# Two MLP norms of a transformer pair: the inverse deviation is multiplied in behind fc1 instead of ahead of it

## The chip, the cores and the metric

One Trainium2 chip, eight cores. Each core works on one image of the batch by itself, and nothing passes between cores. The time is that of the slowest core, in device microseconds (us), as the median of several executions. All times in the text below are read from core 1, the slowest one of the profiled execution. Engines: TensorE (PE), VectorE (DVE), ScalarE (ACT), GpSimd (POOL), and SyncE (SP), which issues the loads.

## The reference

Input x is (8, 16, 16, 192) in float32: 256 tokens of 192 channels per image. Two blocks follow each other, each of the form

```
x = x + attention(layer_norm(x)) @ w_o + b_o
x = x + gelu(layer_norm(x) @ w1 + b1) @ w2 + b2
layer_norm(x) = (x - mean) * (var + 1e-5) ** -0.5 * weight + offset
```

Both have 12 heads, and relative positions for rows and columns are added to the scores. The first has heads of 16 channels in windows of 14 x 14 and an exact gelu, the second heads of 48 channels over the whole image and a tanh gelu. An MLP widens 192 to 768 channels (fc1) and brings them back (fc2). The norms' weights and offsets and all biases are arbitrary numbers, not ones and zeros. The change is about the two norms in front of the MLPs.

## The kernel before, in words

Every engine has one queue, written out by hand at the end of `build`, and executes it in order; engines wait for each other by semaphores. The stages are attention 0 (`a0`), MLP 0 (`m0`), attention 1 (`a1`), MLP 1 (`m1`). The 256 tokens lie as two tiles of 128 partitions (t = 0, 1) by 192 channels; products want them with channels in the partitions. So each norm normalises a tile on VectorE, TensorE transposes it, and the result is split in two parts of fewer bits each (high, `xnH`, by ScalarE; low, `xnL`, by VectorE), because TensorE's fast float32 mode (fp32r) cuts the operands. Weights are split in the same way, and a product is the sum of high x high, low x high and high x low. Channels are cut into c = 0 (128) and c = 1 (the other 64, written twice: 64 partitions hold them for the high part, 64 for the low part).

The norm before (class `Norm`, `dve_run`): VectorE adds the attention's output to tile 0 of x (L530), takes its statistics (L222), the same for tile 1, aggregates (L226), centres both tiles and multiplies them by the weight row (L238). GpSimd computes (var + eps) ** -0.5 per token, one instruction per tile (L231). VectorE then multiplies and adds the offset row (L250, four instructions: two chunks of two tiles). TensorE transposes each into banks 6 and 7 of PSUM (L283). Ahead of that TensorE does some idle products with the identity (`keep_busy`, L275), 6 in front of an MLP and 5 in front of attention 1 (`BUSY`). ScalarE rounds the high parts (L290), VectorE subtracts for the low parts (L294, L297).

fc1 (`six_after_norm`, `five`, L364): six banks of 128 hidden channels by 256 tokens. A first pass of two products per bank needs only the first chunk's high part, a second pass of three products needs the low parts. ScalarE applies gelu from PSUM with the bias (L404), bank after bank, and fc2 (L396) adds up 24 products of 192 columns. VectorE adds the output to x (L410), with fc2's bias already added by GpSimd (`pool_xbias`, L414).

Around MLP 0 the engines also prepare attention 1, in this order:
- ScalarE: high part of the key weights (L1178), wait for the end of attention 0, high part of Q's weights (L1181; its memory was used by attention 0), the norm's high parts, high part of V's weights (L1184), a table load and the six gelus, tables of relative positions (L1151).
- GpSimd: the norm's powers, `pool_xbias`, low part of Q's weights (L1116), low part of V's weights (L1118), the powers of attention 1's norm (L231).
- VectorE: the norm, two memsets of tables (L1229), low part of the key weights (L1231), then the add of MLP 0's output, which is already part of attention 1's norm.
Around MLP 1 there is no such work.

Of the kernel before, what the change touches and what calls it, by code (L numbers as in the profile page):

```python
# [13 lines left out]
F32 = mybir.dt.float32  # L14
F32R = mybir.dt.float32r
# [5 lines left out]
BUSY = ((0, 0), (6, 0), (5, 0), (6, 0))  # L21
P = 128
# [7 lines left out]
NORMS = 4  # L30
# [34 lines left out]
def pack_columns():  # L65
    at = 0
    for name, n in (("ident", P), ("lnw", 2), ("lnb", 2), ("qb0", PAIRS), ("qb0_low", PAIRS), ("kb0", PAIRS),
                    ("kb0_low", PAIRS), ("low16", 1), ("low32", 1), ("low64", 1), ("minus_one_row", 1), ("q_head", 2),
                    ("rel_head", 2),
                    ("tab0h", 2 * WS - 1), ("tab0w", 2 * WS - 1), ("qb1", PAIRS), ("kb1", PAIRS), ("fc1b0", NM),  # L70
# [21 lines left out]
def build(nc, a, out):  # L92
    with ExitStack() as ctx:
# [38 lines left out]
        ln_rows = sb("ln_rows", [P, NORMS - 1, 2, C])  # L132
        centred = sb("centred", [P, NT, C])
        xhat = sb("xhat", [P, NT, 2 * P])
        xnH = sb("xnH", [P, 2, T], F32R)
        xnL = sb("xnL", [P, 2, T], F32R)
# [48 lines left out]
        eps_group = sem("eps_group")  # L185
        table0_zeroed = sem("table0_zeroed")
# [23 lines left out]
        class Norm:  # L210
# [22 lines left out]
            def row(self, i):  # L233
                return ln_rows[:, self.l - 1, i, :]
# [52 lines left out]
            def act_high(self, act):  # L287
                for c in range(2):
                    act.wait_ge(self.xt[c], 1)
                    nc.scalar.copy(xnH[:, c, :], bank[6 + c][:, 0:T]).then_inc(self.high[c], 1)  # L290

            def dve_low(self, dve):
                dve.wait_ge(self.high[0], 1)
                nc.vector.tensor_tensor(xnL[:, 0, :], bank[6][:, 0:T], xnH[:, 0, :].bitcast(F32), ALU.subtract).then_inc(self.low, 1)  # L294

                dve.wait_ge(self.high[1], 1)
                nc.vector.scalar_tensor_tensor(xnL[:, 1, :], xnH[:, 1, :].bitcast(F32), pcol("low64"), bank[7][:, 0:T],  # L297
                                               ALU.mult, ALU.add).then_inc(self.low, 1)

        class FirstNorm(Norm):  # L300
# [31 lines left out]
            def act_high(self, act):  # L332
                w, b = pcol("lnw"), pcol("lnb")
                act.wait_ge(self.xt[0], 1)
                nc.scalar.activation(xnH[:, 0, :], bank[6][:, 0:T], ACT.Identity, scale=w, bias=b).then_inc(self.high[0], 1)  # L335
                nc.scalar.activation(xnT[:, 0, :], bank[6][:, 0:T], ACT.Identity, scale=w, bias=b).then_inc(self.whole[0], 1)

            def dve_high(self, dve):
                w, b = pcol("lnw", 1), pcol("lnb", 1)
                dve.wait_ge(self.xt[1], 1)  # L340
                nc.vector.tensor_scalar(xnH[:, 1, :], bank[7][:, 0:T], w, b, ALU.mult, ALU.add).then_inc(self.high[1], 1)
                nc.vector.tensor_scalar(xnT[:, 1, :], bank[7][:, 0:T], w, b, ALU.mult, ALU.add).then_inc(self.whole[1], 1)

            def dve_low(self, dve):
                dve.wait_ge(self.high[0], 1)
                dve.wait_ge(self.whole[0], 1)
                nc.vector.tensor_tensor(xnL[:, 0, :], xnT[:, 0, :], xnH[:, 0, :].bitcast(F32), ALU.subtract).then_inc(self.low, 1)

            def dve_low_second(self, dve):
                dve.wait_ge(self.high[1], 1)  # L350
                dve.wait_ge(self.whole[1], 1)
                nc.vector.scalar_tensor_tensor(xnL[:, 1, :], xnH[:, 1, :].bitcast(F32), pcol("low64"), xnT[:, 1, :],
# [14 lines left out]
        def six_after_norm(pe, norm, weights, done, second_weights=lambda pe: None):  # L367
# [999 lines left out]
```

## Time and profile before

| | us |
|---|---|
| median of 3 runs (lowest, highest) | 121.43 (121.35, 121.92) |
| the profiled execution's own time | 122.61 |
| its span on core 1, first to last instruction | 120.8 |
| spans of all cores | 118.8 to 120.8 |

| engine | busy us | share of the span |
|---|---|---|
| TensorE, matmuls | 103.0 | 85% |
| TensorE, weight loads | 86.7 | 72% |
| VectorE | 82.0 | 68% |
| ScalarE | 78.3 | 65% |
| GpSimd | 65.3 | 54% |

The profile's page shows each engine's busy time, but busy shares are averages over stages. The chain of waits follows the last instruction back to what released it, step by step, so it names the work that sets the end. A timeline shows one engine's instructions in order, each with its start, its duration and, in brackets, how long the engine was idle before it and what ended that. Neighbouring instructions of one kind are merged there ("x4"). An instruction may start before the one ahead of it has left the pipeline, so starts are often closer than durations. A float32 product of TensorE that isn't fp32r is two instructions.

### The profile page before, as it was taken

Reading aid. Unit: us, or ns where it says so; the run is one execution under the profiler, and the core shown is the slowest. Engines: PE = TensorE matmul, PEld = TensorE weight load, DVE = VectorE, ACT = ScalarE, POOL = GpSimd, SP = SyncE. Lnnn points to the kernel's source line nnn. Section 1 sums busy time; section 2 is a strip of 40 time slices with the busy share of each in tenths; the row PEclk is TensorE's granted clock in tenths of the full one; section 3 lists DMA queues with packets and bytes.
Section 4 is the critical chain, followed back from the end, with each engine's and each line's share of the span. In section 5 each row is a group of like instructions: output and inputs, shape, how many; then the busy total and the mean of one; then the engine's idle time right before and its main releaser. Section 6 shows DMA issues by size and latency. Waiting matters only on the chain.

```text
span 120.8 us, 2459 instructions; the slowest of 8 cores (118.8 to 120.8 us)
## 1 busy us (share of the span) xinstructions
PE 103.0 (85%) x885; PEld 86.7 (72%) x885; DVE 82.0 (68%) x207; ACT 78.3 (65%) x202; POOL 65.3 (54%) x88
## 2 busy tenths in 40 slices
PE   0026999968787989799999999959999999999991
PEld 0016989857565867587997988859869777696990
DVE  5629784789678767578959296999677674667002
ACT  3447999995978588737990397989587481004800
POOL 8300639937958457136997079965676464024000
DMA  3999996998600000000000000000000000000001
GB/s 98 155 309 310 328 343 110 282 342 200 256 0 0 5 0 0 5 0 3 0 0 0 5 0 3 0 5 0 0 3 5 0 0 0 0 0 5 0 0 65
DMA packets 3020, 8.57 MB, mean 71 GB/s; under 512 B 320, under 2 KB 1600, under 8 KB 3008
## 3 DMA queue, kind: packets, MB, share of 16 engines
q1 hardware_dynamic: 3008, 8.42, 23.7%
q8 instruction: 7, 0.11, 0.4%
q14 instruction: 5, 0.04, 0.1%
HBM read 8.22 MB, written 0.20 MB: 70 GB/s over the span
## 4 chain that ended last, share of the span: by engine, by line
PE 57%; ACT 19%; DVE 9%; DMA 5%; POOL 3%; issue 3%; SPq 1%; DVEq 0%; ACTq 0%
PE bank L364 10%; ACT rel_part L646 8%; PE bank L396 6%; PE bank L275 6%; DMA wqkv<-in_wqkv 5%; PE bank L965 5%; PE bank L523 5%; PE bank L950 5%; PE bank L761 4%; PE bank L936 4%; PE bank L943 3%; PE bank L283 3%; ACT Q1W L991 2%; ACT QK_part L819 2%; PE bank L778 2%
## 5 line engine op out<-in xcount | busy, mean ns | idle before, releaser
L508 POOL TENSOR_TENSOR probs<-probs,rsum 112x448 f32<-112x448 f32 (+2 forms) x30 | 25.0, 846 | 13.5 <-DVE rsum L971 7.9
L467 ACT ACTIVATE probs<-bank,nmax 112x224 f32<-112x224 f32 (+1 forms) x48 | 21.6, 469 | 4.3 <-DVE nmax L454 4.3
L454 DVE TENSOR_REDUCE nmax<-bank 112x2 f32<-112x448 f32 (+2 forms) x30 | 17.5, 599 | 2.7 <-PE bank L943 2.5
L653 DVE TENSOR_TENSOR rel<-bank,rel_part 64x384 fp32r<-64x384 f32 x16 | 8.9, 556 | 4.0 <-ACT rel_part L646 3.6
L290 ACT CAST xnH<-bank 128x256 fp32r<-128x256 f32 x6 | 2.2, 374 | 13.3 <-PE bank L283 13.2
L646 ACT ACTIVATE rel_part<-bank,pack 64x384 fp32r<-64x384 f32 x16 | 10.0, 626 | 0.9 <-PE bank L621 0.6
L467 ACT ACTIVATION_READ_ACCUMULATOR probs<-bank,nmax 112x1 f32 (+1 forms) x48 | 10.2, 213 | 0.0
L488 ACT COPY PT<-bank 112x448 f32<-112x448 f32 (+1 forms) x10 | 5.6, 557 | 7.1 <-PE bank L950 4.3
L231 POOL TENSOR_TENSOR lnrs<-lnag,mhalf 128x1 f32<-128x1 f32 x6 | 3.5, 590 | 11.7 <-DVE lnag L226 11.6
L283 PE MATMUL bank<-pack,xhat 128*128 128x128 f32 x16 | 4.5, 357 | 5.8 <-DVE xhat L313 5.8
L488 DVE COPY PT<-bank 128x512 f32<-128x512 f32 (+1 forms) x14 | 9.0, 651 | 0.3 <-PE bank L761 0.2
L283 PEld LDWEIGHTS bank<-pack,xhat 128*128 128x128 f32 x16 | 2.4, 149 | 8.2 <-issue 5.7
L396 PE MATMUL bank<-fc,hT 128*128 128x192 f32 x48 | 8.1, 326 | 0.0
L1105 POOL TENSOR_TENSOR fc_low<-fc,fc_high 128x384 fp32r<-128x384 f32 x8 | 7.8, 1011 | 0.0
L275 PE MATMUL bank<-pack 128*128 128x256 f32 x34 | 7.8, 379 | 0.0
L396 PEld LDWEIGHTS bank<-fc,hT 128*128 128x128 f32 x48 | 7.8, 190 | 0.0
L1038 POOL TENSOR_TENSOR Q1L<-Q1W,Q1H 128x256 fp32r<-128x256 f32 x6 | 5.0, 858 | 4.5 <-DVE Q1H L995 4.5
L364 PE MATMUL bank<-xnH,w0qk_high 128*128 128x256 f32 x12 | 4.5, 375 | 3.1 <-ACT xnH L335 3.1
L761 PE MATMUL bank<-pack,probs 112*112 112x112 f32 x48 | 6.3, 264 | 0.9 <-DVE PTR L488 0.6
L275 PEld LDWEIGHTS bank<-pack 128*128 128x128 f32 x34 | 6.4, 190 | 0.7
L516 DVE TENSOR_SCALAR AO<-bank,pack 128x256 f32<-128x256 f32 x9 | 4.3, 481 | 3.6 <-PE bank L965 2.8
L410 DVE TENSOR_TENSOR x<-bank,xbias 128x192 f32<-128x192 f32 x4 | 1.4, 354 | 7.9 <-PE bank L396 7.9
(172 smaller groups left out, 325.2 us busy)
## 6 DMA issues: line engine op xcount, KB each, us to landing
fc<-in_fc SPq DMA_DIRECT2D x2, 768.0 KB, 14.5
fc<-in_fc SPq DMA_DIRECT2D x2, 576.0 KB, 19.5
wk<-in_wk SPq DMA_DIRECT2D x1, 768.0 KB, 11.3
wq<-in_wq SPq DMA_DIRECT2D x1, 768.0 KB, 12.9
hot_whole<-in_hot SPq DMA_DIRECT2D x1, 672.0 KB, 7.2
wqkv<-in_wqkv SPq DMA_DIRECT2D x3, 192.0 KB, 6.1
wv<-in_wv SPq DMA_DIRECT2D x1, 576.0 KB, 14.2
wo<-in_wo SPq DMA_DIRECT2D x1, 576.0 KB, 20.1
```

Of the source, the lines that this page charges most:

```text
L275: nc.tensor.matmul(to[:, 0:T], ident, pack[:, 0:T], start=True, stop=True)
L283: mm = nc.tensor.transpose(bank[6 + c][:, t * P:(t + 1) * P], xhat[:, t, c * P:(c + 1) * P], ident)
L364: mm = nc.tensor.matmul(dst, lhsT, rhs, start=(i == 0), stop=(i == 4))
L396: mm = nc.tensor.matmul(bank[6 + t][:, 0:C], hT[:, m, t * P:(t + 1) * P], fc2[self.l][:, m, :], start=(m == 0), stop=(m == NM - 1))
L454: nc.vector.tensor_reduce(nmax[0:view.shape[0], u % RING, 0:view.shape[1]], view, AX.X, ALU.max, negate=True)\
L467: nc.scalar.activation(probs[u % PROBS][0:rows, t, 0:cols], view[:, t, :], ACT.Exp, bias=nmax[0:rows, u % RING, t:t + 1], accum_out=esum[0 ...
L488: copy(*self.pt_views(u)).then_inc(self.pt[self.pt_engine(u)], 1)
L508: nc.gpsimd.tensor_tensor(view, view, scale.broadcast_to(list(view.shape)), ALU.mult).then_inc(self.scaled, 1)
L646: nc.scalar.activation(dst, src, ACT.Identity, scale=pcol("low16", rows=rows), bias=bias).then_inc(self.rel_part, 1)
L653: nc.vector.tensor_tensor(dst, src, part, ALU.subtract).then_inc(self.rel_mix, 1)
L761: mm = nc.tensor.transpose(ptb[0:QT, kc * NMAIN + t * QT:kc * NMAIN + (t + 1) * QT], pb[0:QT, t, kc * QT:(kc + 1) * QT], ident[0:QT, 0:QT])
L1105: nc.gpsimd.tensor_tensor(fc1_low[l][:, c, cols], fc1[l][:, c, cols], fc1_high[l][:, c, cols].bitcast(F32), ALU.subtract).then_inc(fc1_low ...
```

## The change

In both MLP norms the rows are only centred ahead of the transposition, with the mean taken from a sum that the residual add writes out beside its result (`accum_out`). The norm's weight, now a column per channel, is applied by ScalarE as the scale of the high part, and by VectorE in the low part. Statistics come behind the centring. The inverse deviation is one GpSimd instruction for both tiles; between fc1's two passes TensorE transposes it, broadcast over 128 columns, into bank 6, VectorE copies it to SBUF (`token_scale`), and once a bank of fc1 is done VectorE multiplies it by that into `hT`. The offset's product with fc1 can't be scaled so: the offset is two extra columns behind the 256 tokens (`LNB`), and VectorE adds its column of the result to fc1's bias (`fc1_bias`); gelu reads `hT` and that bias. GpSimd writes these extra columns once per MLP, in five small instructions. In ScalarE's queue MLP 0's high parts go ahead of Q's weights, and V's weights behind the gelus. Six idle products become two. The norm rows in memory shrink from three pairs to one, the constants grow by ten columns. Attention 1's norm keeps the old form, with 5 idle products.

```diff
-BUSY = ((0, 0), (6, 0), (5, 0), (6, 0))
+BUSY = ((0, 0), (2, 0), (5, 0), (2, 0))
...
+        offset_part = sb("offset_part", [P, LNB])
+        token_scale = sb("token_scale", [P, T])
+        lnsum = sb("lnsum", [P, NT])
+        ln_rows = sb("ln_rows", [P, 2, C])
...
+        class ScaledLaterNorm(Norm):
+            def __init__(self, l, ready):
+                super().__init__(l, ready)
+                self.scales = sem(f"ln{l}_scales")
+            def column(self, name, i=0):
+                return pcol(f"{name}{self.l}", i)
+            def dve_centred(self, dve, c, t):
+                if c == 0:
+                    s, v = self.ready(t)
+                    dve.wait_ge(s, v)
+                src = x[:, t, 0:P] if c == 0 else x[:, t, P:].unsqueeze(1).broadcast_to([P, 2, CB])
+                dst = xhat[:, t, 0:P] if c == 0 else xhat[:, t, P:].rearrange("p (a c) -> p a c", a=2)
+                total = lnsum[:, t:t + 1] if c == 0 else lnsum[:, t:t + 1].unsqueeze(2)
+                nc.vector.scalar_tensor_tensor(dst, total.broadcast_to(list(dst.shape)), -1.0 / C, src, ALU.mult, ALU.add)\
+                  .then_inc(self.xhat, 1)
+            def xhat_before(self, c, t):
+                return NT * c + t
+            def dve_run(self, dve, add):
+                for t in range(NT):
+                    add(dve, t)
+                for c in range(2):
+                    for t in range(NT):
+                        self.dve_centred(dve, c, t)
+                for t in range(NT):
+                    self.dve_stats(dve, t)
+                for t in range(NT):
+                    self.dve_aggregate(dve, t)
+                self.dve_low(dve)
+            def pool_rstd(self, pool):
+                pool.wait_ge(self.mean, NT)
+                nc.gpsimd.tensor_tensor(lnrs[:], lnag[:, :, 1], mhalf[:].broadcast_to([P, NT]), ALU.pow).then_inc(self.rstd, 1)
+            def pool_offset_columns(self, pool):
+                for c in range(2):
+                    nc.gpsimd.tensor_copy(xnH[:, c, T:], self.column("lnb", c).broadcast_to([P, LNB])).then_inc(offset_high, 1)
+            def pool_offset_low(self, pool, before):
+                pool.wait_ge(offset_high, before + 2)
+                nc.gpsimd.tensor_tensor(xnL[:, 0, T:], self.column("lnb").broadcast_to([P, LNB]), xnH[:, 0, T:].bitcast(F32),
+                                        ALU.subtract).then_inc(offset_low, 1)
+                nc.gpsimd.tensor_tensor(offset_part[:], xnH[:, 1, T:].bitcast(F32), pcol("low64").broadcast_to([P, LNB]), ALU.mult)\
+                  .then_inc(offset_high, 1)
+                pool.wait_ge(offset_high, before + 3)
+                nc.gpsimd.tensor_tensor(xnL[:, 1, T:], offset_part[:], self.column("lnb", 1).broadcast_to([P, LNB]), ALU.add)\
+                  .then_inc(offset_low, 1)
+            def act_high(self, act):
+                for c, scale in enumerate((self.column("lnw"), self.column("masked_w"))):
+                    act.wait_ge(self.xt[c], 1)
+                    nc.scalar.activation(xnH[:, c, 0:T], bank[6 + c][:, 0:T], ACT.Identity, scale=scale).then_inc(self.high[c], 1)
+            def dve_low(self, dve):
+                for c in range(2):
+                    dve.wait_ge(self.high[c], 1)
+                    nc.vector.scalar_tensor_tensor(xnL[:, c, 0:T], bank[6 + c][:, 0:T], self.column("lnw", c),
+                                                   xnH[:, c, 0:T].bitcast(F32), ALU.mult, ALU.subtract).then_inc(self.low, 1)
+            def pe_scales(self, pe):
+                pe.wait_ge(self.rstd, 1)
+                for t in range(NT):
+                    mm = nc.tensor.transpose(bank[6][:, t * P:(t + 1) * P], lnrs[:, t:t + 1].broadcast_to([P, P]), ident)
+                mm.then_inc(self.scales, 1)
+        def six_after_norm(pe, norm, weights, done, second_weights=lambda pe: None, width=T, between=lambda pe: None):
 
             pe.wait_ge(norm.high[0], 1)
             for m in range(6):
-                five(bank[m][:, 0:T], *weights(m), xnH, xnL, slice(0, T), "x", slice(0, 2))
+                five(bank[m][:, 0:width], *weights(m), xnH, xnL, slice(0, width), "x", slice(0, 2))
             second_weights(pe)
             pe.wait_ge(norm.low, 2)
+            between(pe)
             for m in range(6):
-                five(bank[m][:, 0:T], *weights(m), xnH, xnL, slice(0, T), "x", slice(2, 5)).then_inc(done, 1)
+                five(bank[m][:, 0:width], *weights(m), xnH, xnL, slice(0, width), "x", slice(2, 5)).then_inc(done, 1)
 
 
         class Mlp:
             def __init__(self, l, func, ready, done):
                 self.l, self.func, self.done = l, func, done
-                self.norm = Norm(2 * l + 1, ready)
+                self.norm = ScaledLaterNorm(2 * l + 1, ready)
                 self.ready = ready
                 self.h, self.g = sem(f"m{l}_h"), sem(f"m{l}_g")
+                self.scaled = sem(f"m{l}_scaled")
                 self.y = [sem(f"m{l}_y{t}") for t in range(NT)]
 
             def pe(self, pe):
                 self.norm.pe_transpose(pe)
                 high, low = fc1_high[self.l], fc1_low[self.l]
                 pe.wait_ge(fc1_low_done[self.l], 4)
+                pe.wait_ge(offset_low, 2 * (self.l + 1))
+                six_after_norm(pe, self.norm, lambda m: tuple((lambda c, w=w: w[:, c, m * P:(m + 1) * P]) for w in (high, low)), self.h,
+                               width=T + LNB, between=self.norm.pe_scales)
 
...
+            def dve_scale(self, dve):
+                dve.wait_ge(self.norm.scales, 1)
+                nc.vector.tensor_copy(token_scale[:], bank[6][:, 0:T]).then_inc(self.norm.scales, 1)
+                dve.wait_ge(self.norm.scales, 2)
+                for m in range(NM):
+                    dve.wait_ge(self.h, m + 1)
+                    nc.vector.tensor_tensor(fc1_bias[:, self.l, m:m + 1], bank[m][:, T:T + 1], pcol(f"fc1b{self.l}", m), ALU.add)\
+                      .then_inc(self.scaled, 1)
+                    nc.vector.tensor_tensor(hT[:, m, :], bank[m][:, 0:T], token_scale[:], ALU.mult).then_inc(self.scaled, 1)
             def act_gelu(self, act):
                 for m in range(NM):
-                    act.wait_ge(self.h, m + 1)
-                    nc.scalar.activation(hT[:, m, :], bank[m][:, 0:T], self.func, bias=pcol(f"fc1b{self.l}", m))\
-                      .then_inc(self.g, 1)
+                    act.wait_ge(self.scaled, 2 * (m + 1))
+                    nc.scalar.activation(hT[:, m, :], hT[:, m, :], self.func, bias=fc1_bias[:, self.l, m:m + 1]).then_inc(self.g, 1)
...
-                nc.vector.tensor_tensor(x[:, t, :], Y_BANK[:, t * C:(t + 1) * C], x[:, t, :], ALU.add).then_inc(self.done, 1)
+                nc.vector.scalar_tensor_tensor(x[:, t, :], Y_BANK[:, t * C:(t + 1) * C], 1.0, x[:, t, :], ALU.mult, ALU.add,
+                                               accum_out=lnsum[:, t:t + 1]).then_inc(self.done, 1)
...
             a0.norm.pool_rstd(pool)
+            pool.wait_ge(ld["pack"], 16)
+            m0.norm.pool_offset_columns(pool)
+            m0.norm.pool_offset_low(pool, 0)
...
             nc.gpsimd.memset(V1[:, :, :, D1:], 0.0).then_inc(zeros_done, 1)
+            m1.norm.pool_offset_columns(pool)
+            m1.norm.pool_offset_low(pool, 3)
...
             nc.scalar.activation(wk1_high[:], wk1[:], ACT.Copy, scale=float(D1 ** -0.5)).then_inc(w1_high_done["k"], 1)
+            m0.norm.act_high(act)
             act.wait_ge(ld["wq1"], 16)
             act.wait_ge(done[0], NT)
             nc.scalar.copy(wq1_high[:], wq1[:]).then_inc(w1_high_done["q"], 1)
-            m0.norm.act_high(act)
+            m0.act_gelu(act)
             act.wait_ge(ld["wv1"], 16)
             nc.scalar.copy(wv1_high[:], wv1[:]).then_inc(w1_high_done["v"], 1)
-            m0.act_gelu(act)
             tables(rel1_table, ("tab1h", "tab1w"), HALF, H, 0, table1_done, table1_zeroed)
...
             m0.norm.dve_run(dve, a0.dve_add)
+            m0.dve_scale(dve)
             for t in rel1_table:
                 nc.vector.memset(t[:], 0.0).then_inc(table1_zeroed, 1)
...
             m1.norm.dve_run(dve, a1.dve_add)
+            m1.dve_scale(dve)
             for t in range(NT):
                 m1.dve_add(dve, t)
...
-    ln_rows = [i[n] for n in ("L0_conv_norm2_w", "L0_conv_norm2_b", "L1_conv_ln1_scale", "L1_conv_ln1_offset",
-                              "L1_conv_ln2_scale", "L1_conv_ln2_offset")]
+    ln_rows = [i[n] for n in ("L1_conv_ln1_scale", "L1_conv_ln1_offset")]
+    for n, w, b in (("1", "L0_conv_norm2_w", "L0_conv_norm2_b"), ("3", "L1_conv_ln2_scale", "L1_conv_ln2_offset")):
+        pack[:, PACK["lnw" + n]] = second_chunk_twice(i[w][:, None])[:, :, 0]
+        pack[:, PACK["lnb" + n]] = second_chunk_twice(i[b][:, None])[:, :, 0]
+        pack[CB:, PACK["masked_w" + n]] = i[w][P:, None]
```

## Rows read from the trace of the kernel before

**Rows 1.** Chain of waits, first MLP: start us, us, work.
```profile
52.07 2.59 PE bank L275 x12
...
55.84 3.79 PE bank L364 x30
59.63 3.90 PE bank L396 x24
63.53 2.16 PE bank L275 x10
65.69 1.02 PE bank L283 x4
```

**Rows 2.** Timeline of VectorE, first MLP: start us, us, engine, line, operation, idle before.
```profile
52.11 0.36 DVE L530 TENSOR_TENSOR x<-bank,x 128x192 f32<-128x192 f32 x1 [1.01 <-PE bank L523]
...
52.77 0.34 DVE L530 TENSOR_TENSOR x<-bank,x 128x192 f32<-128x192 f32 x1
53.03 0.18 DVE L226 BATCH_NORM_AGGREGATE lnag<-lnst 128x2 f32<-128x9 f32 x1
...
54.29 1.14 DVE L250 SCALAR_TENSOR_TENSOR xhat<-centred,lnrs,ln_rows 128x128 f32<-128x128 f32 x4
...
56.90 0.91 DVE L1229 MEMSET rel_table_h<- 128x1024 f32 x1 [0.16 <-issue]
57.98 0.91 DVE L1229 MEMSET rel_table_w<- 128x1024 f32 x1 [0.16 <-issue]
58.81 2.83 DVE L1231 SCALAR_TENSOR_TENSOR wk_low<-wk,wk_high 128x1536 fp32r<-128x1536 f32 x1
62.99 0.36 DVE L410 TENSOR_TENSOR x<-bank,xbias 128x192 f32<-128x192 f32 x1 [1.35 <-PE bank L396]
```

**Rows 3.** Timeline of ScalarE, first MLP.
```profile
53.20 1.47 ACT L1181 CAST wq_high<-wq 128x1536 fp32r<-128x1536 f32 x1 [2.64 <-DVE x L530]
...
56.12 1.16 ACT L1184 CAST wv_high<-wv 128x1152 fp32r<-128x1152 f32 x1
57.30 1.28 ACT L404 ACT_TABLE_LOAD   x1
58.59 2.31 ACT L404 ACTIVATE hT<-bank,pack 128x256 f32<-128x256 f32 x6
```

**Rows 4.** Timeline of GpSimd, first MLP and the norm behind it.
```profile
56.48 3.55 POOL L1116 TENSOR_TENSOR wq_low<-wq,wq_high 128x1536 fp32r<-128x1536 f32 x1
59.96 4.17 POOL L1118 TENSOR_TENSOR wv_low<-wv,wv_high 128x1152 fp32r<-128x1152 f32 x1
64.18 1.16 POOL L231 TENSOR_TENSOR lnrs<-lnag,mhalf 128x1 f32<-128x1 f32 x2
...
70.19 3.33 POOL L1038 TENSOR_TENSOR Q1L<-Q1W,Q1H 128x256 fp32r<-128x256 f32 x4 [4.47 <-DVE Q1H L995]
```

**Rows 5.** Groups by shape: busy us, mean ns of one, idle before.
```profile
L971 DVE RECIPROCAL rsum<-esum 128x2 f32<-128x2 f32 x12 | 1.9, 158 | 1.9 <-ACT probs L467 1.9
...
L294 DVE TENSOR_TENSOR xnL<-bank,xnH 128x256 fp32r<-128x256 f32 x3 | 1.3, 425 | 1.0 <-ACT xnH L290 1.0
...
L290 ACT CAST xnH<-bank 128x256 fp32r<-128x256 f32 x6 | 2.2, 374 | 13.3 <-PE bank L283 13.2
...
L335 ACT ACTIVATE xnH<-bank,pack 128x256 fp32r<-128x256 f32 x1 | 0.6, 560 | 0.0
...
L1105 POOL TENSOR_TENSOR fc_low<-fc,fc_high 128x384 fp32r<-128x384 f32 x8 | 7.8, 1011 | 0.0
...
L322 POOL TENSOR_TENSOR lnrs<-lnag,mhalf 128x2 f32<-128x2 f32 x1 | 0.7, 715 | 1.1 <-DVE lnag L226 1.1
```

**Rows 6.** Timeline of VectorE and GpSimd, 12 to 15 us.
```profile
12.41 1.82 DVE L1214 TENSOR_TENSOR w0qk_low<-wqkv,w0qk_high 128x768 fp32r<-128x768 f32 x2
...
12.99 2.11 POOL L1094 TENSOR_TENSOR w0v_low<-wqkv,w0v_high 128x384 fp32r<-128x384 f32 x1 [7.75 <-ACT w0v_high L1164]
```

**Rows 7.** Stretch from 10.00 us: busy us (instructions) by engine, granted clock, DMA.
```profile
10.00:14.20 4.20, 4.20 (x19) 4.20 (x20) 4.20 (x8) 3.54 (x7) 1.21 (x1) 1.00 1.03 321
```

More of the change, by code:

```diff
@@ L29 @@
 EPS = 1e-5
-NORMS = 4
+LNB = 2
 STATS = 6
@@ L185, in build @@
         eps_group = sem("eps_group")
+        offset_high, offset_low = sem("offset_high"), sem("offset_low")
         table0_zeroed = sem("table0_zeroed")
@@ L289, in act_high @@
                     act.wait_ge(self.xt[c], 1)
-                    nc.scalar.copy(xnH[:, c, :], bank[6 + c][:, 0:T]).then_inc(self.high[c], 1)
+                    nc.scalar.copy(xnH[:, c, 0:T], bank[6 + c][:, 0:T]).then_inc(self.high[c], 1)
             def dve_low(self, dve):
                 dve.wait_ge(self.high[0], 1)
-                nc.vector.tensor_tensor(xnL[:, 0, :], bank[6][:, 0:T], xnH[:, 0, :].bitcast(F32), ALU.subtract).then_inc(self.low, 1)
+                nc.vector.tensor_tensor(xnL[:, 0, 0:T], bank[6][:, 0:T], xnH[:, 0, 0:T].bitcast(F32), ALU.subtract).then_inc(self.low, 1)
                 dve.wait_ge(self.high[1], 1)
-                nc.vector.scalar_tensor_tensor(xnL[:, 1, :], xnH[:, 1, :].bitcast(F32), pcol("low64"), bank[7][:, 0:T],
+                nc.vector.scalar_tensor_tensor(xnL[:, 1, 0:T], xnH[:, 1, 0:T].bitcast(F32), pcol("low64"), bank[7][:, 0:T],
                                                ALU.mult, ALU.add).then_inc(self.low, 1)
@@ L334, in act_high @@
                 act.wait_ge(self.xt[0], 1)
-                nc.scalar.activation(xnH[:, 0, :], bank[6][:, 0:T], ACT.Identity, scale=w, bias=b).then_inc(self.high[0], 1)
+                nc.scalar.activation(xnH[:, 0, 0:T], bank[6][:, 0:T], ACT.Identity, scale=w, bias=b).then_inc(self.high[0], 1)
                 nc.scalar.activation(xnT[:, 0, :], bank[6][:, 0:T], ACT.Identity, scale=w, bias=b).then_inc(self.whole[0], 1)
@@ L340, in dve_high @@
                 dve.wait_ge(self.xt[1], 1)
-                nc.vector.tensor_scalar(xnH[:, 1, :], bank[7][:, 0:T], w, b, ALU.mult, ALU.add).then_inc(self.high[1], 1)
+                nc.vector.tensor_scalar(xnH[:, 1, 0:T], bank[7][:, 0:T], w, b, ALU.mult, ALU.add).then_inc(self.high[1], 1)
                 nc.vector.tensor_scalar(xnT[:, 1, :], bank[7][:, 0:T], w, b, ALU.mult, ALU.add).then_inc(self.whole[1], 1)
@@ L346, in dve_low @@
                 dve.wait_ge(self.whole[0], 1)
-                nc.vector.tensor_tensor(xnL[:, 0, :], xnT[:, 0, :], xnH[:, 0, :].bitcast(F32), ALU.subtract).then_inc(self.low, 1)
+                nc.vector.tensor_tensor(xnL[:, 0, 0:T], xnT[:, 0, :], xnH[:, 0, 0:T].bitcast(F32), ALU.subtract).then_inc(self.low, 1)
             def dve_low_second(self, dve):
@@ L365, in five @@
             return mm
-        def six_after_norm(pe, norm, weights, done, second_weights=lambda pe: None):
+        class ScaledLaterNorm(Norm):
[55 more added lines that the diff above has]
+                mm.then_inc(self.scales, 1)
@@ L389, in pe @@
                 pe.wait_ge(fc1_low_done[self.l], 4)
-                six_after_norm(pe, self.norm, lambda m: tuple((lambda c, w=w: w[:, c, m * P:(m + 1) * P]) for w in (high, low)), self.h)
+                pe.wait_ge(offset_low, 2 * (self.l + 1))
+                six_after_norm(pe, self.norm, lambda m: tuple((lambda c, w=w: w[:, c, m * P:(m + 1) * P]) for w in (high, low)), self.h,
+                               width=T + LNB, between=self.norm.pe_scales)
                 pe.wait_ge(ld[f"fc2_{self.l}"], 32)
@@ L871, in pool_gathers @@
                 pool.wait_ge(gathers_zeroed, 3)
-                for i, src in enumerate((xnH[:, 0:1, :], xnL[:, 0:1, :], xnL[:, 1:2, :])):
+                for i, src in enumerate((xnH[:, 0:1, 0:T], xnL[:, 0:1, 0:T], xnL[:, 1:2, 0:T])):
                     gather(xr[:, i:i + 1, :], src, self.xgath)
```

13 lines of the change are left out of this document (7 added, 6 removed).

## The prediction

> **What bounds the kernel now.** The page's first part comes first: no engine is busy throughout, the tensor engine nearest with 85% (the table of the profile before). So not the busy shares but the order of waits decides, and the chain of waits is read next, at the two MLPs [rows 1]. The reader sees one pattern twice: six idle products to keep the tensor engine warm (2.59 us), four transposes, thirty fc1 matmuls (3.79 us), twenty-four fc2 instructions (3.90 us). While the idle products run, the real work is VectorE's: residual adds, statistics, centring, and a wait for GpSimd's two powers, until the fourth normalised piece ends at 54.29 + 1.14 = 55.43 us [rows 2]. Behind the first MLP comes the second attention's norm, whose first step is the add at 62.99 us. Then the queues of the other three engines around the first MLP were read one by one [rows 2 to 4]. VectorE does two memsets and the low part of the key weights between the norm and that add, and had 1.35 us left over; GpSimd had nothing left: its wv_low ends at 59.96 + 4.17 = 64.13 us and the next power starts at 64.18 us.
>
> **Norm of an MLP.** Removed: two centrings, and the wait for two powers. The weight goes to ScalarE's scale and the offset to two extra columns. VectorE now does add, add, four centred pieces. An add starts .26 us before the next instruction (52.77 to 53.03 us). Each add also writes out its sum, which this trace doesn't show on VectorE: from nothing to one more small instruction of .16 us (the reciprocal, [rows 5]); I take .10, between the ends. Centring starts at 52.11 + 2 x .36 = 52.83 us and takes 1.14 us as the four pieces did, to 53.97 us: 1.46 us earlier.
> The Trainium skill (VectorE: DVE Perf Modes, section "Two Vector instructions with no wait between them") holds that an op that writes out its accumulator is two instructions; by that the readout lies at the upper part of the bounds, and centring starts up to .12 us later. No row here shows it.
> ScalarE's first high part gets a scale: .56 us where the cast took .37 [rows 5]. The second piece is done at 53.44 (.27 behind the first, .34 long) and transposed .38 later (between the fourth piece's end at 55.43 and fc1's start at 55.84 lie a transpose and the hand-over); the high part then takes until 54.43: fc1 starts at 54.46 us instead of 55.84, 1.38 us earlier. Four products of .43 us each fewer cost nothing, since two still end at 52.93 us, where the first piece appears at 53.2.
>
> **Statistics behind the centring.** Two statistics and two aggregates (.27, .27, .12, .19) end at 54.74 us, GpSimd's one power of two columns takes .71 [rows 5]: 55.5 us. The two low parts (about .4 apart) end at 55.6. Twelve first-pass matmuls at 3.79 / 30 = .126 us end at 54.46 + 1.51 = 55.97 us and cover both by .4 us; without that cover the excess would stand on the path.
>
> **Two transposes of the scale.** They are new and in the tensor engine's line. Lower bound: two times 128 columns at the idle products' pace, .43 us; upper: half of the four transposes of 1.02 us plus a wait, .56. I take .50. The two extra columns of 256 add under 1%: .03 us. The second pass ends at 55.97 + .53 + 2.28 = 58.78 us, against 59.63: .85 us earlier (.5 to 1.1 by the bounds).
>
> **The multiplications.** VectorE copies the scale (256 columns, .43 us like the subtraction in [rows 5]) to 57.0 us. Then for each of six banks a one-column add (between .08 and .16, nearest the reciprocal: .12) and a product of 256 columns (.425 long, .34 to the next): .46 us. The sixth ends at 57.0 + .12 + 5 x .46 + .43 = 59.8 us. fc2 takes .65 us per bank from 58.78 us and asks for the sixth result at 61.7; gelu, .4 to .5 us long [rows 3], gives it at 60.3. The first gelu waits for the weight copy (1.47) and the table load (1.28) behind the high parts, 57.65 us, and ends before 58.78. So fc2 covers the loop by over 1 us and stays as long as it is. The second MLP has nothing else in these queues: it keeps the .85 us.
>
> **What is pushed behind it in the first MLP.** This decides. VectorE was free of the norm at 56.74 us; now at 59.8. Queued behind: memset at 59.96, memset 1.08 later, wk_low .83 later, at 61.87 us [rows 2], and only behind it the add of the MLP's output, though that output is there at 62.99 - .85 = 62.1 us. On ScalarE the split of V's weights stood ahead of the gelus; it now starts behind the sixth, .37 us after that one's start at 59.83, and its 1.16 us end at 61.4 us [rows 3]. GpSimd then starts wv_low at 61.4 us, .45 us before VectorE reaches wk_low.
> The rows show that these two don't run side by side. wk_low was issued at 58.81 us while GpSimd's wq_low ran to 60.03, and ended at 61.64: 1.61 us behind it, where two instructions of half its size took 1.82 [rows 2, 4, 6]. wv_low was issued at 59.96 and ended 2.49 us after wk_low. Earlier the same: w0v_low took 2.11 us beside two VectorE subtractions with both inputs in SBUF, and the same size takes 1.01 us otherwise [rows 5, 6]. So: wv_low 61.4 to 64.0 us (2.49, or 3.55 x 1152 / 1536 = 2.66: I take 2.6), wk_low then 1.6 us to 65.6 us, the add at 65.65 us instead of 62.99: 2.65 us later. From there the norm, Q and all of the attention are as before and move with it. GpSimd is free, so its power is no longer late.
> The Trainium skill (SBUF — State Buffer, section "Who interferes with whom") says that whoever issues first gets the shared ports for the whole instruction, and that a VectorE memset here takes none. By that the order GpSimd first is certain, given the two starts; the trace agrees for wq_low against wk_low, but in the w0v_low case the second VectorE instruction (after 13.3 us) went ahead of a GpSimd one waiting since 12.99.
>
> **Nothing.** The five small offset instructions on GpSimd stand once where it idles for 7.8 us ahead of w0v_low, and once in the 4.5 us before Q's low parts (the waits in [rows 4, 6]); even at the .58 us of a one-column power each they fit, and with the cover gone they would cost up to 2.9 us. The constant block grows by ten columns; the norm rows, the last load, shrink to a third.
>
> **Sum.** 2.65 - .85 = 1.8 us more. The profiled execution took 122.61 us, 1.8 more than its span of 120.8: it becomes 124.4. It lies 1.2 us above the median of the runs, 121.43; with the same difference the median becomes 123.2 us.
>
> **Rivals.**
> *The clock falls* (20%). fc2 ends at 62.7 us, the five idle products at 64.8, and the transposes start at 65.69 + 2.65 = 68.3 us: 3.5 us with nothing on the tensor engine, where the chain before has no gap at this place [rows 1]. For: at 10.0 to 14.2 us, behind an idle stretch, 19 matmuls took 4.20 us, .22 each against .126 [rows 1, 7], the pace of the 1.2 GHz level (the view prints a granted clock of 1.00 there, so durations must be read). Against: no row shows a fall from the full clock. Nineteen matmuls of the Q stage would cost 19 x .095 = 1.8 us; with a little hidden behind ScalarE, 1.6: 124.8 us. The Trainium skill (TensorE: Matmul & The Clock Gate, "The HAM clock gate") says the clock halves after idling; by it this rival is likely rather than possible.
> *VectorE wins the ports* (14%): if the loop is .08 us per bank shorter or the gelus late, wk_low runs 61.8 to 63.5 us and the add is .5 us late, but wv_low ends at 66.2 and the power starts 2.0 us late: net +1.2, 122.6 us.
> *No exclusion* (12%): both run side by side; the add .55 us late, wv_low at 64.0 in time for the power: net -.3, 121.1 us. Against it speak the three cases in [rows 2, 4, 6].
> *Not slower: VectorE's queue holds nothing up* (10%). It decides at 62.1 us: if wk_low is done by then, the output's add starts when it is there, and the first MLP loses nothing; but GpSimd's wv_low still runs to 64.0 us, so the power starts only .2 us earlier than at 64.18: net -.2 - .85 = -1.05, 120.4 us. It needs banks at .36 us each (fc1's own pace, the one-column add free) and no holding. For: fc1 delivers a bank each .36. Against: the 3.65 us of memsets and wk_low behind 59.2 us at best give 62.9.
>
> **How the numbers follow.** The forecast has 44%; its own range is 122.4 to 124.0 (gain .5 to 1.1 each, loss 2.2 to 3.0). Slower: 44 + 20 + 14 = 78%; within 0.5% (what a measurement here can just tell from no change, .6 us): 12%; faster: 10%. The range goes from the no-exclusion case to the clock case and leaves out the fast rival.
>
> **What would show it.** Right: fc1 starting 2.35 us behind the first add (now 3.73), fc1 30 + 2 transposes to its end in 4.3 us, wk_low some 3.7 us long and starting after wv_low, the add right behind it, and over 2.5 us more between fc2's end and the Q stage; the last stretch from the second attention's end .85 us shorter. Wrong: wk_low of 1.6 us, VectorE waiting for fc2 in front of the output's add, Q matmuls .21 apart, or a power that the first pass doesn't cover.

## The result: 123.1 us, 0.8% slower, by another path than the forecast's

| | before | after |
|---|---|---|
| median of 5 runs, us | 121.81 | 123.14 |
| ratio after / before, 95% interval | | 1.0081 (1.0044 to 1.0117) |
| the profiled execution's own time, us | 122.61 | 123.14 |
| its span (slowest core), us | 120.8 (core 1) | 121.4 (core 7) |

One of the five executions after, 129.8 us, was in the chip's slower state: it is in the median of 123.14 but not in the ratio, and the median of the other four is 122.87. The forecast was 123.2 us. The time fits, the way to it doesn't: two of the rivals came true together, each MLP gained more than forecast, and the errors nearly cancel. The list of cores was flat before (1.000, one core 0.998); after the change it reads:

```profile
core 0: 120.1 us, clock 0.985
core 1: 119.5 us, clock 0.999
...
core 7: 121.4 us, clock 0.972
```

Core 1 keeps its clock, seven cores don't. In three others of the five executions 7, 6 and 3 cores fell. Starts differ by core by up to 2 us with the load of attention 0's weights (4.18 to 6.08 us long before), so stages are compared from the attention's first residual add. The table is worked out from the timelines of both profiled executions (start of the first matmul of a stage minus start of that add), in us; the end is that of the last add of MLP 1's output, behind which only the stores follow:

| from the first add to | before, all cores | after, core 1 | after, core 7 | forecast |
|---|---|---|---|---|
| first fc1 matmul | 3.74 | 2.09 | 2.08 | 2.35 |
| first fc2 product (its row starts before the chain's) | 7.37 | 5.97 | 5.97 | 6.5 |
| VectorE's add of the MLP's output | 10.88 | 10.62 | 10.63 | 13.5 |
| first matmul of the Q stage | 14.69 | 15.79 | 15.94 | 17.3 |
| from there to attention 1's end | 40.1 | 39.94 | 41.94 | 40.1 |
| from there to the end (second MLP) | 11.88 | 10.50 | 10.50 | 11.0 |
| sum | 66.6 to 66.7 | 66.2 | 68.4 | 68.4 |

So on a core whose clock stays, the change is .4 us faster: +1.10 to the Q stage, -.1 in attention 1, -1.39 in the second MLP. The first MLP won its 1.40 us as well (7.37 to 5.97), but they are inside the +1.10: between fc2's start and the Q stage 2.5 us were lost. Core 7 adds 2.0 us in attention 1's Q stage and .15 ahead of it.

The chain of waits after, from that add (core 7: start us, us, work; it answers to [rows 1]):

```profile
50.90 0.64 DVE x L627 x4
51.54 0.22 DVE xhat L393
...
51.80 0.54 PE bank L289 x2
...
52.37 0.42 ACT xnH L435
...
55.92 2.51 ACT hT L502 x6
58.43 1.05 ACT wv_high L1288
...
59.55 4.53 POOL wv_low L1219
64.08 1.18 POOL lnrs L237 x2
...
65.76 1.00 PE bank L289 x3
...
66.84 7.87 PE bank L370 x45
...
112.54 0.22 PE bank L447 x2
112.76 2.15 PE bank L370 x18
114.91 3.92 PE bank L483 x24
```

The reader sees three things. GpSimd stands on the path with wv_low and its powers, and ahead of it ScalarE with its queue up to V's high part, where TensorE's fc2 and idle products stood. Forty-five matmuls ahead of the tables take 7.87 us, .17 each, where fc1 has .12. And the scale's two transposes (L447) cost .22 us. VectorE's timeline around the first MLP (core 7, answering [rows 2]) and GpSimd's ([rows 4]) say why:

```profile
51.18 0.08 DVE L627 DVE_READ_ACCUMULATOR x<-bank,x 128x1 f32 x1
...
51.46 0.89 DVE L393 SCALAR_TENSOR_TENSOR xhat<-lnsum,x 128x128 f32<-128x128 f32 x4
...
55.79 0.15 DVE L495 TENSOR_TENSOR fc_bias<-bank,pack 128x1 f32<-128x1 f32 x1
55.85 0.41 DVE L497 TENSOR_TENSOR hT<-bank,token_scale 128x256 f32<-128x256 f32 x1
56.18 0.15 DVE L495 TENSOR_TENSOR fc_bias<-bank,pack 128x1 f32<-128x1 f32 x1
...
59.92 1.69 DVE L1335 SCALAR_TENSOR_TENSOR wk_low<-wk,wk_high 128x1536 fp32r<-128x1536 f32 x1
61.53 0.34 DVE L507 TENSOR_TENSOR x<-bank,xbias 128x192 f32<-128x192 f32 x1
...
63.06 1.56 DVE L244 SCALAR_TENSOR_TENSOR centred<-x,lnag,ln_rows 128x192 f32<-128x192 f32 x2
64.83 0.35 DVE L256 SCALAR_TENSOR_TENSOR xhat<-centred,lnrs,ln_rows 128x128 f32<-128x128 f32 x1 [0.20 <-POOL lnrs L237]
```

```profile
59.55 4.53 POOL L1219 TENSOR_TENSOR wv_low<-wv,wv_high 128x1152 fp32r<-128x1152 f32 x1 [1.20 <-ACT wv_high L1288]
64.05 1.20 POOL L237 TENSOR_TENSOR lnrs<-lnag,mhalf 128x1 f32<-128x1 f32 x2
```

wk_low takes 1.69 us, not the forecast 3.7: it isn't held. wv_low, which began .37 us earlier and takes 2.63 us unheld (below), is: it ends 2.47 us after wk_low's end, as before the change. Then it holds the two centrings (1.56 us instead of the .73 of the row below, from the kernel before) and delays the powers to 64.05 us, though the statistics were ready .9 us earlier (at 63.15).

```profile
64.54 0.73 DVE L238 SCALAR_TENSOR_TENSOR centred<-x,lnag,ln_rows 128x192 f32<-128x192 f32 x2
```

TensorE meanwhile (core 7; the brackets are its idle time):

```profile
52.98 0.36 PE L370 MATMUL bank<-xnH,fc_high 128*128 128x258 f32 x1 [0.25 <-ACT xnH L435]
...
60.77 2.32 PE L281 MATMUL bank<-pack 128*128 128x256 f32 x10
65.23 1.53 PE L289 MATMUL bank<-pack,xhat 128*128 128x128 f32 x4 [2.14 <-DVE xhat L256]
```

And its clock by stretches (the number ahead of the last two is the granted clock; core 7):

```profile
63.00:65.30 2.30, 0.16 (x2) 0.07 (x1) 1.98 (x4) 0.00 (x0) 2.30 (x4) 0.97 0.00 0
65.30:67.00 1.70, 1.57 (x5) 0.85 (x6) 1.15 (x4) 0.57 (x2) 1.25 (x6) 0.50 0.00 0
67.00:70.00 3.00, 3.00 (x15) 3.00 (x16) 0.64 (x2) 0.17 (x1) 0.00 (x0) 0.50 0.03 8
70.00:73.00 3.00, 3.00 (x19) 3.00 (x19) 1.45 (x3) 2.58 (x5) 1.25 (x2) 0.67 0.00 0
```

Behind 2.14 us without work the clock is at its lower level, 1.2 GHz, for over 6 us. The last row's .67 is a mean: from 72 us on it is 1.00 again. Fifteen instructions fit in 3 us, where core 1 has twenty-six at the full clock.

### The profile page after: what moved, and what is told of

The parts are those of the page before. It is cut to its first block, busy times and chain, and to the rows that moved or that the text cites. A ratio compares the mean times of both kernels' runs of the same rounds, so it can differ in the third digit from the quotient of the medians.

```text
span 121.4 us, 2467 instructions; the slowest of 8 cores (119.5 to 121.4 us)
## 1 busy us (share of the span) xinstructions
PE 102.6 (85%) x873; PEld 87.0 (72%) x873; DVE 85.2 (70%) x233; ACT 79.1 (65%) x202; POOL 66.4 (55%) x96
## 4 chain that ended last, share of the span: by engine, by line
PE 49%; ACT 23%; DVE 10%; POOL 8%; DMA 4%; issue 3%; SPq 1%; DVEq 0%; ACTq 0%
PE bank L370 12%; ACT rel_part L744 8%; PE bank L1063 5%; PE bank L620 5%; PE bank L1048 5%; PE bank L859 4%; DMA wqkv<-in_wqkv 4%; PE bank L1034 4%; POOL wv_low L1219 4%; PE bank L1041 3%; PE bank L483 3%; ACT QK_part L917 2%; PE bank L876 2%; ACT hT L502 2%; ACT w0qk_high L1261 2%
## 5 line engine op out<-in xcount | busy, mean ns | idle before, releaser
L413 POOL TENSOR_TENSOR lnrs<-lnag,mhalf 128x2 f32<-128x2 f32 x2 | 1.4, 711 | 13.8 <-DVE lnag L232 13.8
L435 ACT ACTIVATE xnH<-bank,pack 128x256 fp32r<-128x256 f32 x4 | 1.8, 475 | 10.6 <-PE bank L289 10.6
L1048 PE MATMUL bank<-pack,probs 128*128 128x128 f32 x48 | 6.5, 275 | 0.0
L1063 PE MATMUL bank<-PT,V 128*64 128x256 f32 x48 | 6.3, 390 | 0.0
L859 PEld LDWEIGHTS bank<-pack,probs 112*112 112x112 f32 x48 | 4.6, 133 | 2.1 <-issue 1.4
L1048 PEld LDWEIGHTS bank<-pack,probs 128*128 128x128 f32 x48 | 5.3, 141 | 1.0 <-issue 1.0
## 6 DMA issues: line engine op xcount, KB each, us to landing
wq<-in_wq SPq DMA_DIRECT2D x1, 768.0 KB, 13.5
```

Of the source, the lines that this page charges most:

```text
L859: mm = nc.tensor.transpose(ptb[0:QT, kc * NMAIN + t * QT:kc * NMAIN + (t + 1) * QT], pb[0:QT, t, kc * QT:(kc + 1) * QT], ident[0:QT, 0:QT])
L1048: mm = nc.tensor.transpose(self.pt_bank(u)[:, kc * T + t * P:kc * T + (t + 1) * P], probs[u % PROBS][:, t, kc * P:(kc + 1) * P], ident)
L1063: mm = nc.tensor.matmul(self.values_bank(g)[HALF * j:HALF * (j + 1), 0:T], V1[:, kc, 2 * g + j, :], PT1[:, (2 * g + j) % 4, kc, :], start= ...
```

## The experiments

Theory A: what is left of the loss is made ahead of attention 1's norm, by two long subtractions on VectorE and GpSimd that now stand in that norm's way, and the clock falls as a consequence of TensorE's idle stretch. Its rivals are named with each run. Times by stage below are taken as in the table above, from the profiled execution; they agree on all eight cores within .1 us unless a range is given or a core has fallen.

### Ten idle products

```diff
-BUSY = ((0, 0), (2, 0), (5, 0), (2, 0))
+BUSY = ((0, 0), (2, 0), (10, 0), (2, 0))
```

> The changed kernel with 10 idle products instead of 5 ahead of attention 1's norm. Theory A (the clock): seven of eight cores lose 1.0 to 2.0 us after the first MLP only because TensorE has nothing to do for 2.1 us there and its clock falls to 0.5. Ten products last 4.3 us and end about when the transposes can start; then all cores keep a granted clock of 1.00, Q's high parts take .12 each, from the first add to the end 66.2 us as core 1 has now, and the time is some 121.4 us, .3 to .4 under the kernel before. Theory B (the loss sits in VectorE's and GpSimd's queues and the clock only follows): the clock is mended but the time stays at 123. Theory C (the two idle products ahead of the MLPs, instead of six, lower the clock later): the clock still falls.

Measured: 121.3 us, ratio .9971 (.9943 to .9999). 66.3 us from the first add to the end on every core, and no core fell in any of five executions. TensorE of core 7:

```profile
60.85 4.48 PE L281 MATMUL bank<-pack 128*128 128x256 f32 x20
65.33 0.33 PE L289 MATMUL bank<-pack,xhat 128*128 128x128 f32 x1
65.85 0.85 PE L289 MATMUL bank<-pack,xhat 128*128 128x128 f32 x3 [0.20 <-DVE xhat L256]
66.98 0.28 PE L370 MATMUL bank<-xnH,wq_low 128*128 128x256 f32 x1
67.10 0.28 PE L370 MATMUL bank<-xnH,wq_high 128*128 128x256 f32 x1
```

The products run up to the first transpose, and Q's matmuls start .12 us apart behind the first. Nothing else moved: the Q stage starts at 15.81. So the clock alone accounts for the 1.1% between this kernel and the changed one (1.0081 / .9971), and theories B and C fall.

### No idle products

```diff
-BUSY = ((0, 0), (2, 0), (5, 0), (2, 0))
+BUSY = ((0, 0), (2, 0), (0, 0), (2, 0))
```

> The changed kernel without idle products ahead of attention 1's norm: TensorE has nothing to do for 2.14 + 2.2 = 4.3 us. Theory A (the longer the idle stretch, the more cores fall, and the longer they stay low): all eight cores fall, earlier than with five products, and each loses 1 to 2 us; the Q stage starts at 15.8 to 16.0 us after the first add. With 10 products none fell, with 5 seven of eight. Theory B (the fall is a matter of the run, not of the stretch): about as many as before.

Measured in one execution: 123.6 us (the kernel before 121.7 beside it); clock .972 on all eight cores; the Q stage starts at 15.92 to 15.94 and takes 41.5 to 42.0 us to attention 1's end, 1.5 to 2.0 more than at the full clock. On core 1:

```profile
65.59 1.52 PE L289 MATMUL bank<-pack,xhat 128*128 128x128 f32 x4 [4.30 <-DVE xhat L256]
```

With ten products no core fell, with five 3 to 7 of eight by execution, with none all eight: the idle stretch decides, and in the middle chance does too, so theory B is right in part.

### V's high part back ahead of the gelus

```diff
-            m0.act_gelu(act)
             act.wait_ge(ld["wv1"], 16)
             nc.scalar.copy(wv1_high[:], wv1[:]).then_inc(w1_high_done["v"], 1)
+            m0.act_gelu(act)
```

> The changed kernel with V's high part back ahead of the gelus. Theory A: gelus start 1.16 us later, covered by fc2; wv_low starts right behind wq_low at 7.5 us after the first add and runs 2.6 us, before wk_low is reached at 9.0 us; wk_low is then held until 10.1 or so and ends at 11.7, its add 1.1 us later than now (10.6), the power no longer late: the Q stage starts near 15.5 us after the first add (now 15.8), so about .3 us gained and an idle stretch of 3 us, in which the clock falls on all cores. Time 122.5 to 123.5. Rival (the moved V part alone is the loss): the Q stage starts at 14.7 as before the change, clock full, time about 120.4.

Measured: 122.09 us, below the range expected, ratio 1.0024 (.9996 to 1.0051): no difference from before that can be told. The Q stage starts at 15.38, not at the rival's 14.7; VectorE and GpSimd, of core 4:

```profile
60.55 2.64 DVE L1335 SCALAR_TENSOR_TENSOR wk_low<-wk,wk_high 128x1536 fp32r<-128x1536 f32 x1
63.11 0.34 DVE L507 TENSOR_TENSOR x<-bank,xbias 128x192 f32<-128x192 f32 x1
```

```profile
58.92 2.65 POOL L1219 TENSOR_TENSOR wv_low<-wv,wv_high 128x1152 fp32r<-128x1152 f32 x1
64.29 1.16 POOL L237 TENSOR_TENSOR lnrs<-lnag,mhalf 128x1 f32<-128x1 f32 x2 [2.72 <-DVE lnag L232]
```

Here wv_low began 1.6 us ahead, and wk_low is held until its end: the mechanism of the forecast, in a variant. The starts came as expected. The clock didn't: I had worked out an idle stretch of 3 us and left out that the later gelus make fc2 later too. It is 1.13 us, and two of eight cores fell, at 1.2 to 1.4 us each; in the ten executions it was one to four.

### Each long subtraction moved by itself

wk_low behind attention 1's norm, and wv_low behind Q's low parts:

```diff
+            a1.norm.dve_run(dve, m0.dve_add)
             dve.wait_ge(w1_high_done["k"], 1)
             nc.vector.scalar_tensor_tensor(wk1_low[:], wk1[:], float(D1 ** -0.5), wk1_high[:].bitcast(F32), ALU.mult, ALU.subtract)\
               .then_inc(w1_low_done["k"], 1)
-            a1.norm.dve_run(dve, m0.dve_add)
```

> The changed kernel with wk_low behind attention 1's norm on VectorE. Theory A: the add of the first MLP's output no longer waits for it, 9.5 us after the first add (now 10.6); wv_low runs unheld from 8.65 for 2.6 us to 11.3 and the power starts then (now 13.2); centring may be held meanwhile. Q stage at 14.0 (now 15.8), TensorE idle under 1 us, clock full everywhere: time about 119.7 us, 2 under the kernel before. Rival (TensorE's idle time is not what lowers the clock): the same starts, but the clock still falls and costs 1 to 2 us: 121.2.

```diff
-            pool.wait_ge(w1_high_done["v"], 1)
-            nc.gpsimd.tensor_tensor(wv1_low[:], wv1[:], wv1_high[:].bitcast(F32), ALU.subtract).then_inc(w1_low_done["v"], 1)
             a1.norm.pool_rstd(pool)
...
             a1.pool_front(pool)
+            pool.wait_ge(w1_high_done["v"], 1)
+            nc.gpsimd.tensor_tensor(wv1_low[:], wv1[:], wv1_high[:].bitcast(F32), ALU.subtract).then_inc(w1_low_done["v"], 1)
```

> The changed kernel with GpSimd's wv_low behind Q's low parts. Theory A: wk_low keeps its 1.69 us (it was not held), the add stays at 10.6 us after the first add, centring and the power are no longer held by wv_low: Q stage 3.8 us behind the add, at 14.4 (now 15.8), clock full: time about 120.1 us. Rival (as predicted on record: VectorE is held by wv_low at wk_low): wk_low would shorten and the add come earlier; it can't by the trace after.

| | time, us | ratio (95%) | add of the output | Q stage | TensorE idle | cores fallen |
|---|---|---|---|---|---|---|
| wk_low later | 119.47 | .9817 (.9791 to .9844) | 9.49 | 13.91 | .24 | 0 |
| wv_low later | 119.82 | .9839 (.9819 to .9860) | 10.63 | 14.42 | 1.01 | 0 |

With wk_low moved the add waits for fc2 again (.40 us), and GpSimd's powers are the limit, straight behind wv_low, which is whole again (core 3):

```profile
59.62 2.63 POOL L1219 TENSOR_TENSOR wv_low<-wv,wv_high 128x1152 fp32r<-128x1152 f32 x1 [1.21 <-ACT wv_high L1288]
62.20 1.21 POOL L237 TENSOR_TENSOR lnrs<-lnag,mhalf 128x1 f32<-128x1 f32 x2
```

With wv_low moved, wk_low keeps its 1.70 us and the add its 10.63, so VectorE wasn't held by wv_low there; the two centrings are back at .71 (core 4):

```profile
60.08 1.70 DVE L1335 SCALAR_TENSOR_TENSOR wk_low<-wk,wk_high 128x1536 fp32r<-128x1536 f32 x1
...
63.23 0.71 DVE L244 SCALAR_TENSOR_TENSOR centred<-x,lnag,ln_rows 128x192 f32<-128x192 f32 x2
```

Both results are within .3 us of what was expected. wv_low's move is worth 15.79 - 14.42 = 1.37 us at the full clock, and wk_low's 1.88.

### Both moved, and the same two moves in the kernel before

> The changed kernel with both moves: wk_low behind attention 1's norm, wv_low behind Q's low parts. Theory A (a queue of work on two engines stands in front of attention 1's norm, and the clock follows the idle stretch): the first MLP's add 9.5 us after the first add, the Q stage 3.8 behind it at 13.3 (key low alone 13.9, V low alone 14.4), clock full: from the first add to the end 13.3 + 40.0 + 10.5 = 63.8 us, time about 118.8 us. Rival: the moved work comes back as a wait in attention 1 (keys' or values' low parts late); then the Q stage starts at 13.3 but the stretch behind it is over 40.1 us.

> The kernel before the change with the same two moves. Theory A: there fc2's end set the add (VectorE had 1.35 us left) and GpSimd's power came .05 us after its statistics, so the moves give nothing: 66.6 us from the first add to the end, ratio 1.00. Rival (the moves are worth about 3 us by themselves and the MLP norms' change is worth nothing): some 118.8 us.

| | time, us | ratio (95%) | Q stage | first add to end |
|---|---|---|---|---|
| change, both moved | 118.92 | .9739 (.9695 to .9784) | 13.30 | 63.8 |
| before, both moved | 121.98 | .9997 (.9964 to 1.0030) | 14.68 | 66.6 |

The moved work doesn't come back: the stretch behind Q's start stays at 40.0 us. In the kernel before it was hidden, and moving it gives nothing. So the change made it late, and with it out of the way both MLPs give 1.39 us each, 2.8 us in all. This version is 2.6% faster than the kernel before and the fastest of this study (no core fell in its four executions). In its chain TensorE is back on the path right through the norm (core 7):

```profile
54.90 0.22 PE bank L447 x2
55.12 2.15 PE bank L370 x18
57.27 3.90 PE bank L483 x24
61.17 2.16 PE bank L281 x10
63.33 1.01 PE bank L289 x4
```

### Six idle products ahead of the MLPs

```diff
-BUSY = ((0, 0), (2, 0), (5, 0), (2, 0))
+BUSY = ((0, 0), (6, 0), (5, 0), (6, 0))
```

on the version with both moves.

> Both moves, and six idle products again ahead of both MLPs. Theory A: the six last 2.6 us, longer than VectorE's shortened way to the first centred piece (.9 us), so TensorE itself is late: fc1 starts some 3.7 us behind the first add instead of 2.1, in both MLPs, and the time is about 3.2 us longer than with two: 122.0 us. Rival (two idle products let the clock fall somewhere): with six some core would be faster, and nothing lost.

Measured: 121.76 us, ratio .9986 (.9958 to 1.0014). fc1 starts 3.43 us behind the first add instead of 2.09, in both MLPs, and the sum is 66.5 us, 2.7 more. With six, all that the change won is gone. Its effect is therefore in both parts together: the products' 2.6 us covered the old norm, and a shorter norm under six products shows nothing. The kernel before with two products was not run; its rows give no gain for it, as fc1 starts at 55.84 us behind the fourth piece, which ends at 55.43, and the products have ended by 54.7 [rows 1, 2]. I had expected fc1 at 3.7: the transposes, all ready by then, take .60 us instead of a chain of waits. On core 1:

```profile
51.63 2.75 PE L281 MATMUL bank<-pack 128*128 128x256 f32 x12
54.23 0.60 PE L289 MATMUL bank<-pack,xhat 128*128 128x128 f32 x4
55.26 0.36 PE L370 MATMUL bank<-xnH,fc_high 128*128 128x258 f32 x1 [0.44 <-ACT xnH L435]
```

### How far ahead GpSimd must be

In the changed kernel a memset of a tile that nothing reads is put ahead of wk_low, of 1024 columns as shown or of 256 (`scratch[:, 0:256]`). Neither kernel leaves anything out.

```diff
+        scratch = sb("scratch", [P, 1024])
...
+            nc.vector.memset(scratch[:], 0.0)
             dve.wait_ge(w1_high_done["k"], 1)
```

> The changed kernel with one more memset of 1024 columns, of a tile nobody reads, ahead of wk_low: wk_low is reached 1.2 to 1.4 us behind wv_low's start instead of .36. Theory P (a GpSimd instruction holds the ports only once it has run for some time): wk_low is now held until wv_low is done, near 11.3 us after the first add, and is 2.8 to 3.1 us long; wv_low keeps its 2.65. Rival (VectorE always goes first): wk_low 1.7 us again, wv_low 4.5.

> The changed kernel with one more memset of 256 columns ahead of wk_low: it is reached some .8 us behind wv_low's start. Theory P: the border between being held and holding lies between .36 and 1.2 us; this tells on which side .8 is: wk_low 1.7 us (goes first) or about 3.4 us (held until wv_low's end).

| wk_low reached after wv_low's start by | wk_low, us | wv_low, us | who waits |
|---|---|---|---|
| .36 (the change) | 1.69 | 4.53 | GpSimd |
| .63 (256 columns) | 3.62 | 2.63 | VectorE |
| 1.44 (1024 columns) | 2.81 | 2.63 | VectorE |
| 1.6 (V's high part first) | 2.65 | 2.63 | VectorE |

In the three lower rows wk_low ends 1.6 us behind wv_low's end, whatever its own start (for 256 columns: 9.29 + 3.62 = 12.91, and 8.66 + 2.63 = 11.29 us). For 256 columns the lead came out at .63 and not at the expected .8. The forecast's lead was .45 us and lies between the first two rows, where no run tells who would have waited; the real one, .36, wasn't enough. Why a lead must be that long isn't shown, and the starts are those that the profile prints. One row of each with the 256 columns (core 0):

```profile
60.39 3.62 DVE L1337 SCALAR_TENSOR_TENSOR wk_low<-wk,wk_high 128x1536 fp32r<-128x1536 f32 x1
```

```profile
59.76 2.63 POOL L1220 TENSOR_TENSOR wv_low<-wv,wv_high 128x1152 fp32r<-128x1152 f32 x1 [1.19 <-ACT wv_high L1289]
```

Both kernels lost more, as they must, since the add comes at 12.8 us: 123.9 us each in one execution, with all eight cores fallen behind 3.2 us of idle TensorE.

## Why the prediction was right in time and wrong in its way

That the time came out is in part luck: a loss ahead of attention 1 that was put too high and a gain per MLP that was put too low stood against a fall of the clock that the sum left out.

**Right.** The chain's reading: the MLP norm ends on VectorE's centring, fc1 follows it at once, fc2 covers the multiplications (the sixth ends 6.95 us behind the first add, fc2's last products need it after 9), and what decides is the work pushed behind the norm in the first MLP. That the two long subtractions exclude each other held in every run in which they met. GpSimd's offset columns, the constants and the single power cost nothing. The second MLP keeps its whole gain. Direction and size of the total came out.

**Mis-sized: the gain per MLP,** .85 us forecast, 1.39 measured. Four terms, each in the same direction, and .58 us together for the .54 that was missing. The adds with the sum's readout start .28 apart and centring .56 behind the first (.72 forecast; the readout is .08 us long and takes no place of its own, .10 was taken): .16 us. The four centred pieces take .89 us, not 1.14, as they were priced by the old pieces; but fc1 waits for the high part of the first two (the bracket of the row at 52.98), so only the distance of the second from the first counts, .22 and not .27: .05 us. The scaled high part is .47 and not .56: .09 us. And the scale's two transposes take .22 us on the path, not .50: .28 us, and half of the lower bound of .43. That bound went by the idle products' .43 us, which are two instructions each (x12 for six), while a transpose is one (x4 for four, [rows 1]): half the columns in half the instructions is a quarter, .11 us each. The count stood in the rows.

**Wrong: who waits for whom.** The step "GpSimd then starts wv_low .45 us before VectorE reaches wk_low" and so holds it. Its two starts were near (.36 us apart), but the conclusion was the reverse: GpSimd was held, 1.9 us longer, by wk_low, and then held the centrings. That is the rival "VectorE wins the ports", which had 14%; its condition was stated as a shorter loop, and the loop was indeed .40 us a bank and not .46, but what decided was that a lead of .36 us isn't enough. Its sizes were off too: the add came .26 us earlier than before the change, not .5 later, and the power 1.1 us late (13.15 us behind the first add, 12.07 before), not 2.0. The Trainium skill (SBUF — State Buffer, section "Who interferes with whom") has the first to issue take the shared pair for the whole instruction; here the trace differs at .36 us and agrees from .63 us on, by the starts that the profile prints, and the measurement decides. The add came at 10.62 and not 13.5 us; the loss ahead of the Q stage was 1.1 us and not 2.65.

**Wrong: the clock.** It had 20% and stood outside the sum. It fell on seven of eight cores behind 2.14 us of idle, less than the 3.5 us that the rival counted with, and cost 1.0 to 2.0 us on each: the whole of the net loss, as the run with ten idle products shows. By the forecast's own starts the idle stretch was longer, so the clock should have been in the sum, not among the rivals. With the metric being the slowest of eight cores, a fall on any one core counts.

Put together for core 7: 1.25 us lost ahead of the Q stage (2.65 forecast), 1.85 by the clock and the spread of that stage (0), 1.39 won (.85) = 1.7 (1.8). The ratio of the executions is 1.0081, 1.0 us.

## What to carry to other kernels

When work on the critical path gets shorter, list what stood hidden beside it on every engine and price it as newly exposed: here two subtractions that cost nothing before took back 2.5 us ahead of the Q stage (15.79 against 13.30) and brought the clock's fall with them, and moving them behind the norm turned a loss of .8% into a gain of 2.6%. An engine's filler against an idle clock has to be sized again whenever the stretch it fills changes: too many products hid the gain, too few cost it. Two instructions that exclude each other should not be left to start at nearly the same time.

## What the runs showed of the hardware

TensorE's idle time ahead of attention 1's norm against cores whose clock fell to its lower level there. The first two rows are from one profiled execution each, the last gives the range over more executions, with their number in brackets:

| idle, us | .24 | 1.01 | 1.13 | 2.14 | 3.2 (two kernels) | 4.30 |
|---|---|---|---|---|---|---|
| cores fallen, of 8 | 0 | 0 | 2 | 7 | 8 and 8 | 8 |
| range over executions | 0 (4) | 0 (4) | 1 to 4 (10) | 3 to 7 (4) | | |

The columns without a range rest on a single execution per kernel. So in these runs a stretch of 1.1 to 2.1 us lowered the clock on some cores, and how many and which varied. Five idle products stand ahead of each of them but the last, which has none. The other kernels with no idle there had no fall. The Trainium skill (TensorE: Matmul & The Clock Gate, section "HAM oscillation — how this bites in real kernels") holds that gaps in TensorE's work can put the clock back to the lower level; the trace agrees. In these runs 1.13 us were already enough on one to four cores.

VectorE's instructions with a column of scalars behind a pointer started further apart than the same size with a fixed number: four pieces of 128 columns took 1.15 us with one (the second attention's norm) and .89 us with a constant. Whether the pointer is the cause wasn't tried: the second kind also reads one column, broadcast, where the first reads a whole row. VectorE's readout of a sum took .08 us and was printed as an instruction of its own, as the Trainium skill (VectorE: DVE Perf Modes, "Two Vector instructions with no wait between them") says; the next instruction started together with it.
